# Opening of a fused attention and experts kernel: the fourth chunk's rows ahead of the low parts, one root and one copy for all row scales

## The edit

VectorE makes the fourth chunk's rows before any low part; the low part of chunk 1 comes before that of chunk 0. GpSimd normalises one tile of each chunk (the first) and VectorE three. The mean squares, the root, its reciprocal, the turn, the copy and the store of the row scales are done once for all 16 tiles, instead of once for each half; the turn stands behind the first score. The four broadcasts are issued one after another behind the one store, and the first two and the last two are still waited for apart. ScalarE makes the high keys before the squares of the ctx blocks 1 to 3. The second ctx block is turned behind the third score instead of the first.

```diff
--- before.py
+++ after.py
@@ -257,9 +257,8 @@
                           for i, n in enumerate(("ctx_ssq", "c_x", "c_root")))
     g.key_rstd, g.key_neg = tiny("key_rstd", [P, MT]), tiny("key_neg", [P, MT])
     eps_ln, eps_norm = tiny("eps_ln", [P, 1]), tiny("eps_norm", [P, 1])
-    rstd_rows = place("rstd_rows", [2 * TPC, 2, P], F32, spot(1, 8) + g.k_size)
+    rstd_rows = place("rstd_rows", [NT, P], F32, spot(1, 8) + g.k_size)
     rstd_dram = nc.dram_tensor("rstd_first", (S,), F32).ap()
-    HALF = 2 * TPC
 
     prep = g.prep = Store()
     (ld_w, ld_small, ld_wv, ld_wih, ld_whh, const0, const1, zeroed, moments, root_ln, rstd_ln, norm_dve, norm_pool,
@@ -298,12 +297,15 @@
     def key_bank(m):
         return high[:, 2:4, 0:width(m, True)]
 
-    def rms_bank(h):
-        return (low[0:HALF, 1, 0:P], high[0:HALF, 2, 0:P])[h]
-
-    GPS = (1, 3)
-    ON_POOL = [[c * TPC + i for i in GPS] for c in range(NC)]
-    ON_DVE = [[c * TPC + i for i in range(TPC) if i not in GPS] for c in range(NC)]
+    rms_bank = high[0:NT, 2, 0:P]
+
+    LOW_ORDER = (1, 0, 2, 3)
+    ON_POOL = [[c * TPC] for c in range(NC)]
+    ON_DVE = [[c * TPC + i for i in range(1, TPC)] for c in range(NC)]
+
+    def low_no(c):
+
+        return LOW_ORDER.index(c) + 1
 
     def normalise(eng, t):
         return eng.tensor_scalar(x_rows[:, t, :], x_rows[:, t, :], mean_var[:, t, 0:1], r_ln[:, t:t + 1],
@@ -329,14 +331,12 @@
             rows(ctx_rows, "ctx", m * TPC, (m + 1) * TPC, ld_ctx[m])
         last = MT - 1
         sp.dma_start(ctx_rows[0:rows_of(last), last, :], a["ctx"][last * P:M, :]).then_inc(ld_ctx[NC - 1], 16)
-        for h in range(2):
-            sp.wait_ge(rms_rows, h + 1)
-            sp.dma_start(rstd_dram[h * 2 * CW:(h + 1) * 2 * CW].rearrange("(t p) -> t p", p=P), rstd_rows[:, h, :]
-                         ).then_inc(rms_stored, 16)
-            sp.wait_ge(rms_stored, 16 * (h + 1))
-            for c in (2 * h, 2 * h + 1):
-                sp.dma_start(g.rstd_all[:, cols(c)], rstd_dram[cols(c)].partition_broadcast(P)
-                             ).then_inc(prep.rms_here[h], 16)
+        sp.wait_ge(rms_rows, 1)
+        sp.dma_start(rstd_dram.rearrange("(t p) -> t p", p=P), rstd_rows[:]).then_inc(rms_stored, 16)
+        sp.wait_ge(rms_stored, 16)
+        for c in range(NC):
+            sp.dma_start(g.rstd_all[:, cols(c)], rstd_dram[cols(c)].partition_broadcast(P)
+                         ).then_inc(prep.rms_here[c // 2], 16)
         matrix(wv[:, :, 0:D], "wvT", ld_wv)
         matrix(wih[:], "wihT", ld_wih)
         matrix(whh[:], "whhT", ld_whh)
@@ -360,7 +360,7 @@
         if c == 2:
             pe.wait_ge(p_done, 1)
         if c == 3:
-            pe.wait_ge(x_lo, 2)
+            pe.wait_ge(x_lo, low_no(1))
         for e in range(DH):
             for i in range(TPC):
                 ins = nc.tensor.transpose(x_bank(c)[:, e, i * P:(i + 1) * P],
@@ -370,7 +370,7 @@
     def turn_ctx(pe, m):
         pe.wait_ge(ld_ctx[m], 16)
         if m == 1:
-            pe.wait_ge(x_lo, 3)
+            pe.wait_ge(x_lo, low_no(2))
         elif m:
             pe.wait_ge(p_done, m)
         for e in range(DH):
@@ -386,7 +386,7 @@
         if m == 0:
             pe.wait_ge(padded, 1)
         if m == 1:
-            pe.wait_ge(rms_rows, 2)
+            pe.wait_ge(rms_rows, 1)
         if m:
             pe.wait_ge(prep.key_lo, DH * m)
         w = width(m, True)
@@ -396,14 +396,11 @@
                                        p_cols[:, e, m * CW:m * CW + w], start=(e == 0), stop=(e == DH - 1))
             ins.then_inc(key_pe, 1)
 
-    def turn_rms(pe, h):
-
-        pe.wait_ge(rms_known, h + 1)
-        if h == 0:
-            pe.wait_ge(x_lo, 1)
-        else:
-            pe.wait_ge(prep.key_lo, DH)
-        nc.tensor.transpose(rms_bank(h), r_rms[:, h * HALF:(h + 1) * HALF], ident[:]).then_inc(rms_pe, 1)
+    def turn_rms(pe):
+
+        pe.wait_ge(rms_known, 1)
+        pe.wait_ge(prep.key_lo, DH)
+        nc.tensor.transpose(rms_bank, r_rms[:], ident[:]).then_inc(rms_pe, 1)
 
     def turn_wv(pe):
         pe.wait_ge(ld_wv, 16)
@@ -433,17 +430,14 @@
         key(pe, 0)
         turn_x(pe, 2)
         turn_x(pe, 3)
-        turn_rms(pe, 0)
 
     def slots_ready(pe, c):
 
-        pe.wait_ge(x_lo, c + 1)
+        pe.wait_ge(x_lo, low_no(c))
         if c == 0:
             pe.wait_ge(prep.key_lo, DH)
-        if c == 1:
-            pe.wait_ge(rms_rows, 1)
         if c == 2:
-            pe.wait_ge(x_lo, NC)
+            pe.wait_ge(x_lo, low_no(3))
 
     prep.opening, prep.slots_ready, prep.turn_ctx, prep.key, prep.turn_rms, prep.turn_wv, prep.fold_gates = (
         opening, slots_ready, turn_ctx, key, turn_rms, turn_wv, fold_gates)
@@ -454,10 +448,9 @@
         nc.scalar.activation(root[:, tiles(c)], mean_var[:, tiles(c), 1], ACT.Sqrt, bias=eps_ln[:]
                              ).then_inc(root_ln, 1)
 
-    def root_of_rms(act, h):
-        act.wait_ge(q_known, h + 1)
-        ts = slice(h * HALF, (h + 1) * HALF)
-        nc.scalar.activation(root[:, ts], q_rms[:, ts], ACT.Sqrt, bias=eps_norm[:]).then_inc(root_rms, 1)
+    def root_of_rms(act):
+        act.wait_ge(q_known, 1)
+        nc.scalar.activation(root[:], q_rms[:], ACT.Sqrt, bias=eps_norm[:]).then_inc(root_rms, 1)
 
     def squares(act, m):
         act.wait_ge(ld_ctx[m], 16)
@@ -490,9 +483,9 @@
             nc.scalar.activation(k_hi[:, dh, m * CW:m * CW + w], key_bank(m)[:, dh, :], ACT.Copy,
                                  scale=g.k_scale[:, dh:dh + 1]).then_inc(key_hi, 1)
 
-    def take_rms(act, h):
-        act.wait_ge(rms_pe, h + 1)
-        nc.scalar.activation(rstd_rows[:, h, :], rms_bank(h), ACT.Copy).then_inc(rms_rows, 1)
+    def take_rms(act):
+        act.wait_ge(rms_pe, 1)
+        nc.scalar.activation(rstd_rows[:], rms_bank, ACT.Copy).then_inc(rms_rows, 1)
 
     def high_values(act, t):
         r = rows_of(t)
@@ -536,22 +529,20 @@
         root_of_ln(act, 2)
         high_slots(act, 0)
         take_ctx(act, 0)
-        root_of_rms(act, 0)
         high_slots(act, 1)
         nc.scalar.activation(g.rw[:, :, 0:8], g.rw_raw[:], ACT.Copy).then_inc(rw_hi, 1)
         root_of_ln(act, 3)
-        squares(act, 1)
         act.wait_ge(scales, 1)
         high_keys(act, 0)
+        root_of_rms(act)
+        high_slots(act, 2)
+        squares(act, 1)
+        high_slots(act, 3)
+        take_rms(act)
         squares(act, 2)
-        root_of_rms(act, 1)
-        high_slots(act, 2)
-        high_slots(act, 3)
-        take_rms(act, 0)
         squares(act, 3)
         root_of_ctx(act)
         take_ctx(act, 1)
-        take_rms(act, 1)
         high_keys(act, 1)
         take_ctx(act, 2)
         high_values(act, 0)
@@ -589,17 +580,15 @@
         for t in ON_DVE[c]:
             normalise(nc.vector, t).then_inc(norm_dve, 1)
 
-    def mean_squares(dve, h):
-
-        ts = slice(h * HALF, (h + 1) * HALF)
-        nc.vector.tensor_tensor(tmp[:, ts], r_ln[:, ts], r_ln[:, ts], ALU.mult)
+    def mean_squares(dve):
+
+        nc.vector.tensor_tensor(tmp[:], r_ln[:], r_ln[:], ALU.mult)
         dve.drain()
-        nc.vector.tensor_tensor(q_rms[:, ts], tmp[:, ts], mean_var[:, ts, 1], ALU.mult).then_inc(q_known, 1)
-
-    def rms(dve, h):
-        ts = slice(h * HALF, (h + 1) * HALF)
-        dve.wait_ge(root_rms, h + 1)
-        reciprocal_root(dve, r_rms[:, ts], q_rms[:, ts], EPS_NORM, root[:, ts]).then_inc(rms_known, 1)
+        nc.vector.tensor_tensor(q_rms[:], tmp[:], mean_var[:, :, 1], ALU.mult).then_inc(q_known, 1)
+
+    def rms(dve):
+        dve.wait_ge(root_rms, 1)
+        reciprocal_root(dve, r_rms[:], q_rms[:], EPS_NORM, root[:]).then_inc(rms_known, 1)
 
     def low_slots(dve, c):
         dve.wait_ge(x_hi, c + 1)
@@ -638,16 +627,14 @@
         dve.wait_ge(ld_small, 16 * 7)
         nc.vector.tensor_scalar(g.k_scale[:], g.w_slot[:], SCALE, None, ALU.mult).then_inc(scales, 1)
         moments_of(dve, 2)
-        mean_squares(dve, 0)
         rows_of_chunk(dve, 2)
-        rms(dve, 0)
         moments_of(dve, 3)
+        rows_of_chunk(dve, 3)
+        low_slots(dve, 1)
+        mean_squares(dve)
         low_slots(dve, 0)
-        rows_of_chunk(dve, 3)
-        mean_squares(dve, 1)
         low_keys(dve, 0)
-        low_slots(dve, 1)
-        rms(dve, 1)
+        rms(dve)
         low_slots(dve, 2)
         low_slots(dve, 3)
         rms_of_ctx(dve)
@@ -809,9 +796,9 @@
                 prep.slots_ready(pe, c)
                 score(0, c, 0)
                 if c == 0:
+                    prep.turn_rms(pe)
+                if c == 2:
                     prep.turn_ctx(pe, 1)
-                if c == 1:
-                    prep.turn_rms(pe, 1)
             prep.key(pe, 1)
             prep.turn_ctx(pe, 2)
             for c in range(NC):
```

## The program it belongs to

```python
# x: 2048 x 256, ctx: 1601 x 256, D = 256
slots, P = layernorm(x), ctx
Pn = rmsnorm(P, input_norm_w)                 # x * rsqrt(mean(x*x) + 1e-6) * w
k_proj, v_proj = Pn @ Wk.T, Pn @ Wv.T
for _ in range(3):
    sn = rmsnorm(slots, slot_norm_w)
    scores = (sn @ Wq.T) @ k_proj.T * D ** -0.5
    attn = softmax(scores, axis=-2)           # over the 2048 slots
    attn = attn / (sum(attn, axis=-1) + 1e-6)
    updates = attn @ v_proj
    slots = gru_cell(updates, slots, ...)
x = x + tanh(g_xattn) * slots
x = x + tanh(g_ffn) * experts(layernorm(x))   # one shared expert, top 2 of 7 routed ones
```

## Where the time went without the edit

| | before |
|---|---|
| median of 3 runs | 1224.51 us (1223.85 to 1225.7) |
| the profiled execution, its time | 1222.69 us |
| its span in the profile | 1220.6 us |
| PE busy | 1186.6 us (97%) |
| DVE busy | 878.9 us (72%) |
| ACT busy | 683.7 us (56%) |
| POOL busy | 247.2 us (20%) |
| PE share of the chain that ended last | 87% |
| mean granted TensorE clock | 0.996 |

### Profiler output for the unedited kernel

How to read it: one execution, slowest core, us unless ns; L and a number is a source line. 1 busy time by engine, 2 the same in 40 slices (tenths; PEclk the granted TensorE clock), 3 DMA queues, 4 the chain that set the end, 5 groups by cost and what they waited for, 6 DMA issues and landing times.

```text
span 1220.6 us, 19941 instructions
## 1 busy us (share of the span) xinstructions
PE 1186.6 (97%) x7253; PEld 1044.6 (86%) x7253; DVE 878.9 (72%) x1640; ACT 683.7 (56%) x1105; POOL 247.2 (20%) x244
## 2 busy tenths in 40 slices
PE   5999999999999999999999999999999999999996
PEld 3788778877887888778787889999999999999996
DVE  6587745766876576687776776646888888888884
ACT  5677633336665333476653233335777777777772
POOL 3431004410000252000014510063111212112121
PEclk9999999999999999999999999999999999999998
DMA  4200029100000100000113000045587888878854
GB/s 141 95 1 1 1 66 166 38 1 1 1 1 1 35 1 1 1 1 1 70 35 104 1 1 2 1 152 163 182 247 235 249 253 226 253 236 240 257 156 147
DMA packets 61998, 114.75 MB, mean 94 GB/s; under 512 B 5709, under 2 KB 39886, under 8 KB 61902
## 3 DMA queue, kind: packets, MB, share of 16 engines
q1 hardware_dynamic: 53758, 104.26, 28.5%
q0 software_dynamic: 7008, 9.21, 4.1%
q10 hardware_dynamic: 1136, 0.02, 0.1%
HBM read 95.02 MB, written 18.45 MB: 93 GB/s over the span
## 4 chain that ended last, share of the span: by engine, by line
PE 87%; DVE 4%; ACT 4%; issue 2%; DMA 2%; DVEq 1%; POOLq 0%; POOL 0%; SPq 0%; ACTq 0%
PE quad L108 27%; PE quad L109 27%; PE quad L110 27%; PE quad L851 1%; ACT E L978 1%; PE quad L868 1%; PE quad L1709 1%; DMA routed<-y_rows,target 1%; ACT E L984 1%; DVE ring_lo L1116 1%; ACT ring_hi L973 1%; DMA routed_here<-routed 1%; PE quad L859 1%; PE quad L1766 1%; PE quad L423 0%
## 5 line engine op out<-in xcount | busy, mean ns | idle before, releaser
L1861 ACT ACTIVATE act_g<-quad 128x256 f32<-128x256 f32 x216 | 83.0, 385 | 161.8 <-PE quad L110 161.3
L108 PE MATMUL quad<-h_hi,a_hi 128*128 128x256 f32 x480 | 137.3, 286 | 1.3 <-DVE hid L1931 1.3
L1931 DVE TENSOR_TENSOR hid<-act_g,quad 128x256 f32<-128x256 f32 x216 | 90.2, 418 | 65.3 <-PE quad L110 60.2
L109 PE MATMUL quad<-h_hi,a_lo 128*128 128x256 f32 x480 | 135.9, 283 | 0.0
L110 PE MATMUL quad<-h_lo,a_hi 128*128 128x256 f32 x480 | 135.7, 283 | 0.0
L108 PE MATMUL quad<-ring_hi,v_hi 128*128 128x512 f32 (+1 forms) x312 | 125.2, 401 | 4.0 <-DVE ring_lo L1116 3.0
L978 ACT ACTIVATE E<-E,neg_max,key_rstd 128x2048 f32<-128x2048 f32 (+1 forms) x39 | 81.9, 2100 | 78.6 <-DVE neg_max L1105 78.6
L2200 POOL DMA_INDIRECT routed<-y_rows,target x38 | 64.8, 1704 | 300.1 <-ACT y_rows L1844 295.3
L1116 DVE TENSOR_TENSOR ring_lo<-E,ring_hi 128x512 fp32r<-128x512 f32 (+1 forms) x156 | 108.9, 737 | 23.1 <-ACT ring_hi L973 22.6
L108 PE MATMUL quad<-h_hi,k_hi 128*128 128x512 f32 (+1 forms) x312 | 124.7, 400 | 0.7 <-DVE mx L1096 0.7
L109 PE MATMUL quad<-h_hi,k_lo 128*128 128x512 f32 (+1 forms) x312 | 123.2, 395 | 0.0
(11 more groups left out here) (289 smaller groups left out, 3306.8 us busy)
## 6 DMA issues: line engine op xcount, KB each, us to landing
w_raw<-in_w SPq DMA_DIRECT2D x138, 512.0 KB, 4.8
expert_in<-zeros SPq DMA_DIRECT2D x2, 2451.0 KB, 29.4
ex_rows<-expert_in SPq DMA_DIRECT2D x16, 258.0 KB, 4.6
racc<-rinv SPq DMA_DIRECT2D x12, 256.0 KB, 3.9
a_raw<-in_w SPq DMA_DIRECT2D x6, 512.0 KB, 4.9
x_rows<-in_x SPq DMA_DIRECT2D x4, 512.0 KB, 7.9
routed<-zeros SPq DMA_DIRECT2D x2, 1024.0 KB, 19.9
routed_here<-routed SPq DMA_DIRECT2D x4, 512.0 KB, 5.5
```

Source lines behind the costliest of these rows:

```text
L108: nc.tensor.matmul(dst, w_hi, m_hi, start=start, stop=False)
L109: nc.tensor.matmul(dst, w_lo, m_hi, start=False, stop=False)
L1861: nc.scalar.activation(act_g[:, k % HIDDEN], gates[:, k % 2, :], ACT.Silu).then_inc(act_done, 1)
L1931: nc.vector.tensor_tensor(hid[:, k % HIDDEN], act_g[:, k % HIDDEN], gates[:, 2 + k % 2, :], ALU.mult).then_inc(hid_done, 1)
```

## Timing with the edit

New time over old: 0.9981, so close to no change.

| | before | after |
|---|---|---|
| median of 22 executions each | 1225.7 us (1223.03 to 1228.77) | 1223.51 us (1220.9 to 1228.74) |
| ratio | | 0.9981, 95% interval 0.9972 to 0.999 |
| the profiled execution: time, span | 1222.69, 1220.6 us | 1222.63, 1220.9 us |

The ratio is 2.3 us of 1225.7 (0.0019 x 1225.7), with an interval of 1.2 to 3.4 us. So the change is a small gain, and on its middle value one within 0.2%. A part of it lies outside the profiled span: in all 22 executions of the changed kernel the time is 1.68 to 1.78 us more than the span, in those of the kernel before whose span is on record 2.03 to 2.12. For this difference, 0.34 us on the mean, no trace shows a cause.

The account below looks back on a forecast made before the run. The first score product's start, behind VectorE's work in the first 40 us, was taken to set the gain: 1224.5 us less 0.8 at the second keys and a little for the clock gave 1223.5, range 1221.6 to 1225.3.

Parts of the forecast that it names:

- the likeliest case: Whole kernel: 1223.5 us, with a chance of 0.81 for a time within 0.2% of the kernel before.
- the clock: TensorE, 0.73 between 26 and 32 us: may give back up to 1 us more if idle time comes in shorter pieces.
- What bounds the opening: First 40 us: TensorE waits 4.6 us for VectorE, then is busy from 28.25, so the first score product's start counts.
- The term that was mis-sized: VectorE's opening: fourth chunk's rows end at 23.0 us, so first score at 27.3 instead of 28.25, 0.95 us won.
- The saved root work of the first half: VectorE in the opening: it loses the first half's root work; no size given.
- The third tile: VectorE in the opening: it takes three tiles of each chunk, 0.4 us more for each chunk.
- The wait of 0.2 us: Second score: waits some 0.2 us for the fourth low part; second keys near 34.5 instead of 35.32, 0.8 us won.
- The step that failed: TensorE's turn of the fourth chunk: the low part of chunk 1 (1.21 us) lets it start at 24.3 instead of 26.45.
- The broadcasts off the path: Scale rows go out near 29.6 us, all four broadcasts land near 37.3; off the path, as exponentials follow TensorE.
- The slower case: ScalarE's root of all sixteen tiles holds up copies, low keys and broadcast; exponentials 3 us later, 1227.3 us; slower 0.05.

Follow-up runs that it names:

- the shorter filler: The kernel before with four more 128x512 products on TensorE in its 4.6 us wait for the low part of chunk 1: 1224.38 us, ratio 1.0003.

## Review

### Why the prediction was right in time and too small in gain

**The forecast and the gain.** 1223.5 us was forecast and 1223.51 measured, and no change beyond 0.2% was the likeliest case. But the forecast took 1.0 us off a median of 1224.5 from three executions, and measured is a gain of 2.3 us (1.2 to 3.4) on a median of 1225.7 from 22. The number met the time because the starting point rose by 1.2 us. The gain was more than twice the sum: the opening gave 1.77 us where the sum had 0.8 and 0.2 for the clock, and 0.34 us lie outside the profiled span, of which the forecast had nothing. That the time was met to 0.01 us is luck.

**The main cause.** The row scales' mean squares, root and reciprocal are made once for 16 tiles and no longer in two halves of 8. That takes the first half's steps out of VectorE's chain, which has hardly a gap until TensorE's first score. With these steps alone put back into the changed kernel, the first score started 1.17 us later (counted from VectorE's first moments of x, as all starts here). At a mean clock of 0.992 the kernel then took 1227.17 to 1227.52 us, where the changed one took 1225.73 and 1225.99; its second keys came 2.28 us later, as a low clock stood under the scores as well.

With the row scales once for all tiles as the only part of the change in the kernel before, the second keys started 1.45 us earlier, of 1.77 us for the whole change. This share is less sure. VectorE's low part of chunk 1 was only 0.50 us earlier, since in that execution a low clock under the first keys (5.89 us for 3.70) made the low keys wait 0.87 us; the other 0.95 us are TensorE's, which had the turn of chunk 3 and the scores at full clock. So it is shown that the root steps held up the first score by 1.2 us; their exact share of the 1.77 us is not.

The saving can be had because such a step costs nearly the same for 16 columns as for 8. The kernel before, first half:

```profile
16.83 0.95 DVE L309 TENSOR_SCALAR x_rows<-x_rows,mean_var,rstd_col 128x256 f32<-128x256 f32 x2 [0.51 <-issue]
17.71 0.18 DVE L576 RECIPROCAL r_rms<-root 128x8 f32<-128x8 f32 x1
...
18.61 1.40 DVE L566 BATCH_NORM_STATS2 ln_stats<-x_rows 128x6 f32<-128x256 f32 x4
```

The changed kernel, all 16 tiles:

```profile
26.44 0.24 DVE L567 RECIPROCAL r_rms<-root 128x16 f32<-128x16 f32 x1
...
27.36 2.52 DVE L595 TENSOR_TENSOR h_lo<-quad,h_hi 128x1024 fp32r<-128x1024 f32 x2
```

From the reciprocal to the next work it is 0.90 us for 8 columns and 0.92 for 16. Besides, with halves VectorE stands idle for 0.51 us ahead of the third chunk's rows, waiting for nothing that the profile shows; the changed kernel has no such gap there. The Trainium skill, page "VectorE: DVE Perf Modes", section "The TRN2 errata — SBUF-src ops pay a fixed extra latency per instruction", says that such operations pay a fixed cost each, once for a large tile and again for every small one. These rows agree.

**What bounds the opening: right.** TensorE was said to wait 4.6 us there for VectorE, and to work nearly without a gap behind the first score, so that the first score's start is what counts. With extra products keeping TensorE at full clock ahead of the first keys, these took 3.60 us instead of 5.40 and the first score did not move (21.31 us from VectorE's first moments in both): VectorE sets it.

**The term that was mis-sized.** The forecast put the fourth chunk's rows at an end of 23.0 us, the low keys' end and the first score at 27.3, and the second keys near 34.5. Measured: low part of chunk 1 from 22.53, first score 26.67, second keys 33.75. The gain at the first score was 1.58 us, not 0.95, and 1.77 at equal arrival of x. Most of it is the end of the fourth chunk's rows, put 0.47 us too late. The saved root work of the first half had been named without a size: it is 0.90 us from the reciprocal on, and the idle 0.51 us before it. The third tile was charged four times at 0.4 us: in the changed kernel three tiles take 1.14 us together where two took 0.81, so a chunk pays 0.33. From the start of the low part of chunk 1 to the first score it is 4.14 us (26.67 less 22.53), where the forecast had 4.3. The wait of 0.2 us that it set for the fourth chunk's low part came as 0.22.

**The step that failed: the reason.** The gain was argued from the new order, in which the low part of chunk 1 comes first and the turn of chunk 3 starts at 24.3 us instead of 26.45. With VectorE's order alone put back in the changed kernel, TensorE waited for that low part again (1.91 us), but the first score came only 0.36 us later and the second keys started at 28.41 us from the first moments against 28.39. What the earlier turn wins, the low keys behind it take away again.

**The broadcasts off the path: right.** Said to have landed near 37.3 us; the second half's drain starts at 37.47, and the first exponential 1.56 us earlier than before (40.91 against 42.47 us), as much as the first score.

**The clock: a price in the trace, none in the time.** The forecast allowed up to 1 us for it. In the kernel before a granted clock of 0.60 stood over 26 to 30 us, under the turn of chunk 3 (1.94 us) and the first score product (0.78). From the start of that turn to the second keys it was 8.87 us; with extra products that kept TensorE at full clock there, 7.52 and 7.60. So the low clock cost 1.3 us on that path. In the changed kernel it is 1.00 there and 0.59 over 18 to 22 us, under the first keys, behind 2.63 us in which TensorE waited, and costs nothing: with these keys at full clock the first score did not move. The gain of the clock and that of the root steps overlap, as TensorE's turn and scores wait for VectorE, and they are not told apart in the whole kernel: the shorter filler in the kernel before brought the second keys 0.98 us forward, but its time was the same within 1.6 us faster and 2.2 slower (ratio 1.0003, 0.9987 to 1.0018). The Trainium skill, page "TensorE: Matmul & The Clock Gate", section "What's actually happening", says that the array's clock passes all pulses or half of them, according to how busy it has lately been. The traces come near to that: products of one kind start 0.23 us apart at a granted clock of 1 (166.28 and 166.51 us) and 0.42 apart in a low stretch (162.68 and 163.10), not quite twice as far.

**The slower case did not come.** A root of all sixteen tiles was feared to hold up copies and keys. It starts at 24.11 us, behind the keys' copies, and nothing on TensorE's path waits for it. (3 us on 1224.5 is 1227.5, where the forecast had 1227.3 for this case.)

**Why the profiled executions hide the gain.** The changed kernel is 1.60 us ahead at 131 us and 0.02 at 285. In between it had a granted clock of 0.76 and 0.81 over 160 to 168 us, right behind a wait of 1.41 us for the low gate weights and among one-column products; the kernel before had the same wait (1.43 us) and a clock of 1.00 in its profiled execution. The low stretch is worth an estimated 1.7 us (4 us at 0.24 less and 4 at 0.19 less than full clock). With the row sums one tile later, the wait went and the median came to 1221.09 us, 0.9966 of the kernel before (0.9955 to 0.9978); it had a low stretch too, at 172 to 180 us (0.79), so the wait and the low clock are not shown to belong together.

What GpSimd's one tile for two, the high keys ahead of the squares and the later turn of the second ctx block give was not tried alone. Together with the order of the low parts and with where the low clock falls they make up the remaining 0.3 us at the second keys.

### What to carry to other kernels

Where one engine's chain of small steps sets the start of the bound engine, count its instructions: small work made twice over half the columns cost nearly twice here, and joining it was worth more than reordering what stands around it. Ask too whether a low clock stands on the path or beside it: the same stretch cost 1.3 us under the turn and the scores and nothing under the keys of the changed kernel. Count milestones from the arrival of the first data and without waits for later loads; without this, 1.45 us of gain read as a loss here. Before a profiled execution is compared with another, compare their granted clock stretch by stretch: one low stretch of few us was nearly as large as the whole effect.

### What the runs showed of the hardware

- TensorE's clock falls in different places in different executions of one kernel. Behind a wait of 1.41 to 1.43 us near 160 us and among one-column products, the profiled execution of the kernel before kept 1.00 over 164 to 168 us, that of the changed kernel had 0.81, and the changed kernel with its roots in halves 0.57 over 164 to 172 us.
- A change of the opening can go with more loss later than in the opening itself: with the roots in halves the second keys came 2.28 us later, but the median 5.65 us (1229.16 against 1223.51, taken at different times; by the two ratios to the kernel before, 6.6 us).
- The granted clock lay under the turn of a chunk (8 transposes in 1.94 us at 0.60, 1.06 at 1.00) or under the keys (8 products in 5.40 us at 0.59, 3.60 at 1.00). The wait just before does not tell which: behind 1.15 us the keys took 3.70 us in the profile of the kernel before, and behind 1.16 us 5.33 in that of the same kernel with four extra products later on.
- A product of plain f32 with 512 columns is two instructions of 0.44 us each at full clock (nine of them 7.94 us), so a filler counted by calls was twice as long as it seemed.
